# Sixty-five unread 512-column products in TensorE's waits, in the first routing and at the end of the second attention

**Profile.** How to read it: one execution, slowest core, us unless ns; L and a number is a source line. 1 busy time by engine, 2 the same in 40 slices (tenths; PEclk the granted TensorE clock), 3 DMA queues, 4 the chain that set the end, 5 groups by cost and what they waited for, 6 DMA issues and landing times.

```text
span 430.9 us, 12796 instructions
## 1 busy us (share of the span) xinstructions
PE 362.4 (84%) x4463; PEld 259.1 (60%) x4463; DVE 341.1 (79%) x978; ACT 269.1 (62%) x591; POOL 241.5 (56%) x362
## 2 busy tenths in 40 slices
PE   3978999998489999999999799898745999999900
PEld 2644666666336666666665467686623898888800
DVE  6876579998877788788866678989877899999707
ACT  3674578898337555666556789777722766766504
POOL 7860357776605557666563045436786456666630
PEclk9996569999669999999999999989965899999965
DMA  7358796000001111011001400000113222332136
GB/s 200 81 175 250 239 384 231 2 4 3 1 2 50 50 49 51 2 48 50 2 7 27 70 3 3 3 14 29 45 45 96 81 81 83 95 83 69 46 98 224
DMA packets 30837, 33.15 MB, mean 77 GB/s; under 512 B 3908, under 2 KB 22606, under 8 KB 30776
## 3 DMA queue, kind: packets, MB, share of 16 engines
q1 hardware_dynamic: 27164, 25.84, 21.2%
q0 software_dynamic: 2496, 5.18, 3.5%
q10 hardware_dynamic: 1116, 1.31, 0.9%
HBM read 15.22 MB, written 15.01 MB: 70 GB/s over the span
## 4 chain that ended last, share of the span: by engine, by line
PE 57%; DVE 16%; POOL 9%; issue 9%; ACT 4%; DMA 3%; SPq 0%; POOLq 0%; ACTq 0%; DVEq 0%
PE ps L1433 11%; PE ps L1435 10%; PE ps L1434 10%; PE ps L1665 6%; PE ps L1524 4%; DVE area L1026 3%; POOL sorted_rows L783 3%; PE ps L1480 2%; PE ps L1595 2%; PE ps L1498 2%; DMA keys<-expert_sums 2%; POOL area L819 2%; PE ps L1796 1%; POOL expert_sums L839 1%; PE ps L1535 1%
## 5 line engine op out<-in xcount | busy, mean ns | idle before, releaser
L819 POOL TENSOR_TENSOR area<-area 128x512 f16<-128x512 f32 x44 | 51.0, 1158 | 43.2 <-ACT area L587 43.2
L1433 PE MATMUL ps<-w,area 128*128 128x128 f16 (+1 forms) x360 | 63.7, 219 | 0.3 <-POOL area L819 0.2
L1435 PE MATMUL ps<-w,area 128*128 128x128 f16 (+1 forms) x360 | 63.7, 219 | 0.0
L1434 PE MATMUL ps<-w,area 128*128 128x128 f16 (+1 forms) x360 | 63.7, 219 | 0.0
L1433 PE MATMUL ps<-area,w 128*128 128x512 f16 (+1 forms) x180 | 60.3, 335 | 3.3 <-DVE area L1349 1.6
L839 POOL DMA_INDIRECT expert_sums<-area x46 | 46.2, 1005 | 29.4 <-ACT area L609 19.3
L1434 PE MATMUL ps<-area,w 128*128 128x512 f16 (+1 forms) x180 | 60.0, 334 | 0.0
L1435 PE MATMUL ps<-area,w 128*128 128x512 f16 (+1 forms) x180 | 60.0, 334 | 0.0
L1026 DVE TENSOR_REDUCE area<-ps 128x8 f32<-128x512 f32 x64 | 41.3, 687 | 15.7 <-PE ps L1665 14.5
L583 ACT ACTIVATE area<-ps 128x512 f32<-128x512 f32 x44 | 26.3, 597 | 37.0 <-PE ps L1435 36.4
L633 ACT ACTIVATE area<-ps,b_now 128x256 f32<-128x256 f32 x92 | 36.2, 474 | 11.9 <-PE ps L1435 11.7
(11 more groups left out here) (239 smaller groups left out, 1025.6 us busy)
## 6 DMA issues: line engine op xcount, KB each, us to landing
sorted_rows<-filler_rows SPq DMA_DIRECT2D x16, 528.0 KB, 6.3
w_stage<-in_L_ffn_W SPq DMA_DIRECT2D x8, 512.0 KB, 4.0
w<-sorted_rows SPq DMA_DIRECT2D x23, 132.0 KB
keys<-area SPq DMA_DIRECT2D x32, 48.0 KB
area<-in_ctx SPq DMA_DIRECT2D x4, 256.0 KB, 4.9
keys<-expert_sums SPq DMA_DIRECT2D x4, 256.0 KB, 5.5
keys<-expert_sums ACTq DMA_DIRECT2D x4, 256.0 KB, 6.3
out<-x_res SPq DMA_DIRECT2D x8, 128.0 KB, 1.9
```

The lines of the kernel that those rows point to most:

```text
L819: nc.gpsimd.tensor_tensor(hid[:, n % 4, 1, :], gated[:, n % 4, :], hid[:, n % 4, 0, :], ALU.subtract).then_inc(q["lo"], 1)
L1433: pe.matmul(dst, lhs[0], rhs[0], start=start, stop=False, **kw)
L1434: pe.matmul(dst, lhs[0], rhs[1], start=False, stop=False, **kw)
L1435: return pe.matmul(dst, lhs[1], rhs[0], start=False, stop=stop, **kw)
```

**Starting point.**

| | us |
|---|---|
| median of the runs shown | 434.04 (433.28 to 478.7) |
| profiled execution, its own time | 432.72 |
| its span, first to last instruction | 430.9 |
| TensorE busy | 362.4 (84%) |
| VectorE busy | 341.1 (79%) |
| ScalarE busy | 269.1 (62%) |
| GpSimd busy | 241.5 (56%) |
| mean granted TensorE clock | 0.907 of full speed |

**Computes.**

```python
x = x + xattn0(layernorm(x), ctx)        # 16 heads of 8, q @ Wq.T + bq, softmax, @ Wo.T + bo
x = x + ffn0(layernorm(x))               # top 2 of 8 experts, silu(x w_g) * (x w_u) @ w_d, hidden 176
x = x + xattn1(layernorm(x), ctx)
x = x + ffn1(layernorm(x))               # top 2 of 8 experts, gelu(x W1 + b1) @ W2 + b2, hidden 512
```

**Change tried.** A helper issues `n` products of 512 columns into a bank that nothing uses at that place, each with its own start and stop. They wait for nothing, raise no semaphore and are read by nobody. They are put into TensorE's program ahead of instructions that wait: 28 of them from step 15 of the first attention to the logits of part 4 (banks 3 and 4), 37 from `last_steps` to the first `up` of `experts1` (banks 5 and 6).

```diff
+            def unread_products(n, bank, c0, c1):
+                for _ in range(n):
+                    pe.matmul(ps[:, bank, c0:c1], wT[:, 0, 1, :], ctx_T[:, 0, 0:c1 - c0], start=True, stop=True, skip_group_check=True)
 ...
                     if alive(t - 1):
+                        if l == 0 and t >= TILES - 1:
+                            unread_products(6, 3, 0, 512)
                         pe.wait_ge(q["on"], 2 * T)
 ...
                     if alive(t - 1):
+                        if l == 0 and t >= TILES - 1:
+                            unread_products(1, 3, 0, 512)
                         pe.wait_ge(q["ot"], T)
 ...
                     turn_output(LAST)
+                    unread_products(3, 5, 0, 512)
                     project_output(LAST)
                     turn_row(LAST - 2)
                     bank7_read(LAST + 1)
                     pe.wait_ge(q["res"], done + LAST)
+                    unread_products(1, 5, 0, 512)
                     row_logits(LAST - 2)
                     part_ranks(3)
+                    unread_products(1, 5, 0, 512)
                     pe.wait_ge(q["on"], 2 * (done + LAST + 2))
                     turn_output(LAST + 1)
+                    unread_products(2, 5, 0, 512)
                     project_output(LAST + 1)
                     bank7_read(LAST + 2)
                     for j in range(LAST - 1, TILES):
+                        unread_products((1, 2, 0)[j - LAST + 1], 5, 0, 512)
                         turn_row(j)
+                        unread_products((1, 9, 1)[j - LAST + 1], 5, 0, 512)
                         row_logits(j)
+                    unread_products(5, 5, 0, 512)
                     part_ranks(4)
 ...
             def routing(l):
                 q = F[l]
+                unread_products(2, 4, 0, 512)
                 turn_part(l, 3)
+                unread_products(11, 4, 0, 512)
                 turn_part(l, 4)
+                unread_products(1, 4, 0, 512)
                 part_logits(l, 3)
 ...
                 first_biases(0)
+                unread_products(7, 5, 0, 512)
                 turn(0)
                 turn(1)
+                unread_products(4, 6, 0, 512)
                 pe.wait_ge(q["b1"], 1)
```

**Forecast.** It took TensorE's half-speed clock to bound the kernel only where others wait for TensorE. Gains of 1.3 and 1.6 us, 2.9 off 434.04, gave 431.1; allowing for the hole it predicted 431.3 us, range 429.5 to 434.5.

**Effect.** The edit saved 0.74% of the run time.

The changed kernel takes 430.61 us (median of 22 runs, 427.42 to 434.15), the kernel before on the same chips 433.31 us (22 runs). The ratio is 0.9926, with a 95% interval of 0.9906 to 0.9946: a gain of about 3 us, well outside the noise of so many runs and well within the 2% that was set as the bound of "no change". The predicted 431.3 us is 0.7 us off, and the sign and the range hold. Those 0.7 us are those of the starting point: the kernel before was put at 434.04 us (3 runs) and has 433.31 over 22; a gain of 2.7 us was forecast and 2.7 measured.

A forecast was written before the change was run, and what follows sets the result against it.

The forecast's parts named there:

- First place, 1.3 us: First routing, near 112 to 125 us: full speed gains 0.12 us at tile 15's turn and 1.16 at the weights' turn.
- The 0.1 us of the turns: First routing: tile 15's turn takes 0.33 us instead of 0.45, so VectorE's ranking starts 0.12 us sooner.
- the turn of the weights right behind L1265: First routing: the expert weights' turn starts some 0.05 us behind VectorE's L1265 instead of behind `gate_up`, gaining 1.16 us.
- The forecast 0.6 us of VectorE's idle time ahead of the copy: First routing, a sign of being right: VectorE's idle time before its copy falls from 1.32 to about 0.6 us.
- Second place, 1.6 us: Near 316 to 337 us: full speed gains 0.55 us through logits and ranks plus 1.05 us through `up(0)`.
- VectorE is nearly full from there on, so this 1.05 us carries: Second place: ScalarE gets `up(0)`'s second half earlier, and the 1.05 us gained lasts because VectorE is nearly full afterwards.
- the 0.5 us: Second place: faster logits products and the turn between them bring ranks and VectorE's chain to L1349 0.55 us earlier.
- The rival of the hole: The clock falls in the emptiness near 327 us, spoiling the second place while the first gains: 432.9 us, chance 0.30.
- the 0.2 it allowed: Second place, clock fallen near 327 us: a loss of 0.2 us, taken between a gain and a loss of 1.6.
- The sum, 2.9 us: Both places together: 1.3 us from the first and 1.6 us from the second, if the clock stays up.
- All half-speed time as path (the rival at 417 us): Both places: all 34.1 us at half speed are path and half goes, 17 us, giving 417; chance 0.02.
- Slower in the first place (436.6): The clock falls before the eleven products, making tile 15's turn 1.55 us late; with the nine's 1.0, 436.6 us; chance 0.11.

The follow-up runs named there:

- e10_delay: The kernel before plus the first routing's 28 products, with VectorE making its copy L1270 three times: 433.18 us, ratio 0.9977 to the kernel before.
- e2_second: Only the 37 products at the end of the second attention, added to the kernel before: 433.86 us, ratio 1.0014.
- e1_first: Only the 28 products of the first routing, added to the kernel before: 431.25 us, ratio 0.9919.
- e11_first_again: The kernel before plus only the first routing's 28 products, run again later on another chip: 430.45 us, ratio 0.9908.
- e3_eight: The changed kernel with all 65 products in place but 8 columns instead of 512: 433.37 us, ratio 0.9978 to the kernel before.
- e4_filled: The changed kernel with six more products between the last logits and the biases: 430.29 us, ratio 0.9886 to the kernel before.
- e8_after_again: The changed kernel run once more without an edit: 429.85 us, ratio 0.9914 to the kernel before.
- e6_early: e4_filled plus twelve unread products in two early TensorE waits of the first attention: 430.24 us, ratio 0.9929 to the kernel before.

**Why the prediction was right or wrong.**

**First place, 1.3 us: right, and sized right by this pair.** The 0.1 us of the turns, the turn of the weights right behind L1265, and the copy 1.2 us sooner are all in the trace. Over the traces the gain is a little less: L1265 to L1315 takes 2.25 or 2.26 us in all seven traces with the 28 products (leaving out `e10_delay`), and 2.74 to 3.57, mean 3.25, in the six without them. The lowest, 2.74, is `e2_second`, where the clock had fallen and rose again at 119.9 us, as the weights (L1265) were being formed. Mean gain 1.0, with the turns 1.1 us. The forecast 0.6 us of VectorE's idle time ahead of the copy was a slip: 1.32 less the 1.16 gained is 0.16, and the rows above show about 0.1, from the end of L1276 at 121.94 to 122.06.

**Second place, 1.6 us: the step failed.** It is worth nothing that the timed runs can show (1.0014), and the failing sentence is "VectorE is nearly full from there on, so this 1.05 us carries". What stands before it held where the clock stayed up: the gathered tile did allow the 0.5 us (the first L1349 at 10.65 us instead of 11.15). The rival of the hole had described what happens in some executions (the profiled one loses 0.6 us by it, near the 0.2 it allowed). But where the clock stays up it is no gain of that size either, which no case of the prediction had: in two traces 1.3 and 1.1 us are won by the second L1367 and spent waiting for tile 5, whose load hangs on GpSimd's last scatter; in the third, 0.7 us are won and 0.3 left. What was missing was the question who comes next behind the stage that got faster. SyncE's wait on `sc` and the row of scatters stood in the trace of before: tile 5's load starts 18.82 us behind the last deviation and its turn 21.41 us behind it, 2.6 us in which the load must also land.

**The sum, 2.9 us: right in size, by luck, and not in its parts.** Half of it was a gain that didn't come, and a gain that nobody forecast took its place. Timed, the 28 products alone give 3.05 us (`e1_first`) and 3.65 (`e11_first_again`), the place itself shows 1.1 to 1.3. About 2 us are **open**.

The traces say this much of where they may lie. The mean of the seven executions with the 28 products is 430.5 us and that of the six without 432.8. Of these 2.3 us, 1.1 are at the place, 0.4 are ahead of it (first attention up to the turn of tile 14, 74.76 against 75.19, where only six of the products lie, at its end) and 0.65 are in the second attention up to the last deviation (84.60 against 85.25). Each of these two columns scatters by some 3 us or more between executions of one kernel, so neither share is shown to be more than chance. The fall near 240 us is in three of the six without and one of the eight with them, which is suggestive and too few.

The six traces without are also no fair sample: their mean is 0.9 us under that of their kernels' timed medians, and `e2_second`'s, at 429.82 us, is the fastest of its 12 executions. None of the three traces of before is of its slowest common kind: 13 of the 75 timed executions have a mean granted clock of 0.894 and take 435.8 us on average, while the 24 at 0.905 and 0.906 take 433.3.

In the timed executions the mean granted clock is 0.902 for the kernel before (75 executions) and 0.924 for the 28 products (20 executions). On 430 us this is 2 x 0.022 x 430 = 19 us less at half speed, while the place itself has 13.7: some 5 us come or go elsewhere, and at 0.42 us each, the price measured in the dense loop, they would be worth 2. That is an estimate that would close the sum, not a finding, and one run speaks against pricing by the mean clock: `e2_second` has 0.922 too and gains nothing. No run here changed the falls of the second attention alone.

**All half-speed time as path (the rival at 417 us): refuted.** By the Trainium skill, "TensorE: Matmul & The Clock Gate", section "Terms", the penalty is about the throttled time times one minus the share of pulses passed, here one half. The measurements disagree: against `e3_eight`, `e4_filled` on the same chip is 3.1 us faster and `e8_after_again` 3.5, with 34 us less at half speed in the two places, where the rule gives 17. Even where TensorE was the bound, in the loop of `e10_delay`, it was 0.42 per microsecond, and 13.7 us at the start cost nothing in the five traces where they began before 37 us.

**Slower in the first place (436.6): did not come.** The clock was at full speed there in all eight traces with the 28 products, and in the changed kernel's first one the eleven took 2.54 us in a wait that had been 3.10.

**The best version.** `e4_filled` (0.9886), `e11_first_again` (0.9908), `e8_after_again` (0.9914), `e1_first` (0.9919) and `e6_early` (0.9929) can't be told apart; their intervals overlap. The 28 products of the first routing are all that is needed.

**What to carry to other kernels.**

Half speed cost something here only where TensorE ended a wait, so follow from each half-speed instruction to who waits for it, and then on to what that stage needs next: a gain ends at the next input that wasn't moved, here, in two of three traces, a load behind a row of eight scatters on another engine. Where falls of the clock vary between executions, a pair of traces differs by more than the change does. Time each half of the change alone, and profile the unchanged kernel more than once, before a difference between traces is put down to the edit.

**What the hardware showed that was not expected.**

- Unread products were free in a real wait and cost 0.42 us each where the clock had already fallen: seven of them held the path for 2.96 us. The filler that should keep the clock is the first victim when it doesn't.
- TensorE can be busy without a break and be at half speed all the while: before, it was busy 14.98 of the 15 us from 40 to 55 us, at a clock of 0.50 throughout, with small products and turns. In the first routing, the clock came back at 125.3 us, right behind `gate_up`'s twelve 512-column products.
- The kernel before had 13.7, 20.5 and 23.9 us at half speed at the start of the first attention in its three profiled executions, and a fall near 241 us in two of the three.
- The load behind the same row of scatters started late in two of the three traces in which the clock stayed up: 4.25 us after the last scatter's start in `e8_after_again`, 4.90 in `e4_filled` and 3.58 in `e6_early`, against 3.06 before.
